# The sheaf's node stage by groups of columns, attention's source row spread by a diagonal, and its last weights applied in the fold

### Which function is being tuned?

```python
# third layer, after the messages of all edges are known
agg = segment_sum(msg, col)                   # with each node's self-loop
lap = elu(agg)
coeff = 1.0 + tanh(epsilons)
x = layernorm(x + (coeff * x - lap))
# fourth layer
e  = leaky_relu(x[src] @ a_src + x[dst] @ a_dst, 0.01)
ex = exp(e - segment_max(e, dst)[dst])
hm = segment_sum(ex[:, None] * x[src], dst) / segment_sum(ex, dst)   # 0 where a node has no edge
h  = concatenate([x, hm], axis=1) @ lin_w.T + lin_b
x  = layernorm(x + relu(h))
```

### What does the change do?

In the node stage each group of four columns has a semaphore of its own for its gathers. The part of the sum that needs no gathered row is formed in a buffer `rest` first, already multiplied by `has` and `dis`; then each group is scaled, added, put through the exponential and centred, with a group's centring behind the next group's first operations. The last weights of attention are loaded in this stage. In attention the shares of sources and destinations are weighted sums over x on VectorE; the sources' share is put on the diagonal of a 128 by 512 buffer and spread to all partitions by a product with ones; ScalarE copies it out twice. x is transposed for a product with its own half of the last weights and the bias row, kept in `base`. Behind the loop the fold multiplies the sums by the other half of the last weights (stacked twice), and `base` is added. The diff, without declarations of attention's buffers and the unchanged lines:

```diff
-    def fold_sums(self, pe):
-        pe.wait_ge(self.summed, NC + 1)
+    def fold_sums(self, pe, weight):
         for c in range(NC):
-            ins = pe.matmul(self.flat[:, F * c:F * c + F], self.sums[:, P * c:P * c + P], self.fold[:, :], start=True, stop=True)
+            if c == NC - 1:
+                pe.wait_ge(self.summed, NC + 1)
+            ins = pe.matmul(self.flat[:, F * c:F * c + F], self.sums[:, P * c:P * c + P], weight, start=True, stop=True)
         ins.then_inc(self.folded, 1)
...
+            "loaded", "dv", "lowered", "grew", "tanhed", "spread_known", "rooted", "weighted"))
+        got = [ph.sem(f"got{g}") for g in range(NG)]
...
+            load_attention_weights(sp, io, keep["att"], weighted)
+            sp.wait_ge(weighted, 16 * ATT_LOADS)
...
                 pool.indirect_dma_start(agg[:, c, :], None, dram["sums"],
-                                        bass.IndirectOffsetOnAxis(keep["last_idx"][:, c:c + 1].bitcast(U32), 0)).then_inc(got, 16)
+                                        bass.IndirectOffsetOnAxis(keep["last_idx"][:, c:c + 1].bitcast(U32), 0)).then_inc(got[c // 4], 16)
...
-            dve.wait_ge(got, 16 * NC)
             for q in range(3):
-                s.do(dve.tensor_tensor(part[:, :, :], edge_rows[:, q:q + 1, :].to_broadcast([P, NC, F]), spread(across[:, q, :]),
+                to = part if q else rest
+                s.do(dve.tensor_tensor(to[:, :, :], edge_rows[:, q:q + 1, :].to_broadcast([P, NC, F]), spread(across[:, q, :]),
                                        ALU.mult))
-                s.do(dve.tensor_tensor(agg[:, :, :], agg[:, :, :], part[:, :, :], ALU.add))
-            s.do(dve.tensor_tensor(agg[:, :, :], agg[:, :, :], spread(has[:, :]), ALU.mult))
-            s.do(dve.tensor_tensor(agg[:, :, :], agg[:, :, :], keep["loops"][:, :, :], ALU.add))
-            s.do(dve.tensor_tensor(agg[:, :, :], agg[:, :, :], spread(keep["dis"][:, :]), ALU.mult))
-            dve.tensor_scalar(low[:, :, :], agg[:, :, :], 0.0, None, ALU.min).then_inc(lowered, 1)
-            s.do(dve.tensor_scalar(agg[:, :, :], agg[:, :, :], 0.0, None, ALU.max))
+                if q:
+                    s.do(dve.tensor_tensor(rest[:, :, :], rest[:, :, :], part[:, :, :], ALU.add))
+            s.do(dve.tensor_tensor(rest[:, :, :], rest[:, :, :], spread(has[:, :]), ALU.mult))
+            s.do(dve.tensor_tensor(rest[:, :, :], rest[:, :, :], keep["loops"][:, :, :], ALU.add))
+            s.mark(dve.tensor_tensor(rest[:, :, :], rest[:, :, :], spread(keep["dis"][:, :]), ALU.mult))
+            s.mark(dve.tensor_tensor(has[:, :], has[:, :], keep["dis"][:, :], ALU.mult))
             dve.wait_ge(tanhed, 1)
             s.do(dve.tensor_scalar(coeff[:, :], coeff[:, :], 2.0, None, ALU.add))
             for d in range(D4):
-                s.mark(dve.tensor_scalar(part[:, :, H16 * d:H16 * d + H16], keep["x"][:, :, H16 * d:H16 * d + H16],
+                s.mark(dve.tensor_scalar(grow[:, :, H16 * d:H16 * d + H16], keep["x"][:, :, H16 * d:H16 * d + H16],
                                          coeff[:, d:d + 1], 1.0, ALU.mult, ALU.add))
             dve.wait_ge(dv, s.n)
-            s.do(dve.tensor_tensor(part[:, :, :], part[:, :, :], agg[:, :, :], ALU.subtract))
-            dve.wait_ge(grew, 1)
-            s.do(dve.tensor_tensor(part[:, :, :], part[:, :, :], grown[:, :, :], ALU.subtract))
-            norm_vector(dve, s, w, 1, part[:, :, :], keep["x"][:, :, :])
+            def each(t, k, n):
+                return t[:, k:k + n].rearrange("p (c o) -> p c o", o=1).to_broadcast([P, n, F])
+            def gathered(g):
+                k, n = 4 * g, len(GROUPS[g])
+                sums = agg[:, k:k + n, :]
+                dve.wait_ge(got[g], 16 * n)
+                s.do(dve.tensor_tensor(sums, sums, each(has, k, n), ALU.mult))
+                s.do(dve.tensor_tensor(sums, sums, rest[:, k:k + n, :], ALU.add))
+                dve.tensor_scalar(low[:, k:k + n, :], sums, 0.0, None, ALU.min).then_inc(lowered, 1)
+                s.do(dve.scalar_tensor_tensor(part[:, k:k + n, :], sums, 0.0, grow[:, k:k + n, :], ALU.max, ALU.subtract))
+            def centre(g):
+                k, n = 4 * g, len(GROUPS[g])
+                m, sq = part[:, k:k + n, :], square[:, k:k + n, :]
+                dve.wait_ge(grew, g + 1)
+                s.do(dve.tensor_tensor(m, m, grown[:, k:k + n, :], ALU.add))
+                s.do(dve.tensor_reduce(mean[:, k:k + n], m, AX.X, ALU.add))
+                s.do(dve.tensor_scalar(mean[:, k:k + n], mean[:, k:k + n], 1.0 / F, None, ALU.mult))
+                s.do(dve.tensor_tensor(m, m, each(mean, k, n), ALU.subtract))
+                s.do(dve.tensor_tensor(sq, m, m, ALU.mult))
+                s.do(dve.tensor_reduce(var[:, k:k + n], sq, AX.X, ALU.add))
+                dve.tensor_scalar(var[:, k:k + n], var[:, k:k + n], 1.0 / F, LN_EPS, ALU.mult, ALU.add).then_inc(spread_known, 1)
+            for g in range(NG):
+                gathered(g)
+                if g:
+                    centre(g - 1)
+            centre(NG - 1)
+            dve.wait_ge(rooted, 1)
+            s.do(dve.reciprocal(rstd[:, :], dev[:, :]))
+            s.mark(dve.scalar_tensor_tensor(keep["x"][:, :, :], part[:, :, :], -1.0, spread(rstd[:, :]), ALU.mult, ALU.mult))
...
         @block.scalar
         def _(act):
             act.wait_ge(loaded, 64)
             act.activation(coeff[:, :], coeff[:, :], ACT.Tanh).then_inc(tanhed, 1)
-            act.wait_ge(lowered, 1)
-            act.activation(grown[:, :, :], low[:, :, :], ACT.Exp).then_inc(grew, 1)
-            norm_scalar(act, w, 1)
+            for g in range(NG):
+                k, n = 4 * g, len(GROUPS[g])
+                act.wait_ge(lowered, g + 1)
+                act.activation(grown[:, k:k + n, :], low[:, k:k + n, :], ACT.Exp).then_inc(grew, 1)
+            act.wait_ge(spread_known, NG)
+            act.activation(dev[:, :], var[:, :], ACT.Sqrt).then_inc(rooted, 1)
+ATT_LOADS = 6
+def attention_weights(ctx, nc):
+    def sb(name, shape):
+        return ctx.enter_context(nc.sbuf_tensor(f"att_{name}", shape, F32))
+    return {"wa": sb("wa", [P, 2, F]), "own": sb("own", [AUG, F]), "mean": sb("mean", [P, F])}
+def load_attention_weights(sp, io, w, weighted):
+    for k in range(2):
+        sp.dma_start(w["wa"][:, k, :], io["L3_gnn_attn_w"][F * k:F * k + F, :].rearrange("f o -> o f").to_broadcast([P, F])).then_inc(weighted, 16)
+    sp.dma_start(w["own"][0:F, :], io["lin_T"][0:F, :]).then_inc(weighted, 16)
+    sp.dma_start(w["own"][F:AUG, :], row(io["L3_gnn_lin_b"])).then_inc(weighted, 16)
+    for k in range(2):
+        sp.dma_start(w["mean"][F * k:F * k + F, :], io["lin_T"][F:P, :]).then_inc(weighted, 16)
 def attention_phase(nc, io, dram, keep, out):
...
+        @block.gpsimd
+        def _(pool):
+            pool.memset(all_ones[:, :], 1.0).then_inc(blank, 1)
+            pool.wait_ge(blank, 1)
+            pool.memset(fT[F:AUG, :], 1.0).then_inc(blank, 1)
         @block.tensor
         def _(pe):
-            for c in range(NC):
-                ins = pe.transpose(flat[0:F, P * c:P * c + P], keep["x"][:, c, :], keep["ident"][:, :])
-            ins.then_inc(turned, 1)
-            pe.wait_ge(loaded, 64)
-            pe.wait_ge(copied, 1)
-            for c in range(NC):
-                pe.matmul(pa[:, 7, c:c + 1], fT[:, P * c:P * c + P], wa[:, 1:2], start=True, stop=True)
-            for k in range(0, NP, SW):
-                m = min(SW, NP - k)
-                ins = pe.matmul(flat[:, k:k + m], wa[:, 0:1].to_broadcast([F, P]), fT[:, k:k + m], start=True, stop=True)
-            ins.then_inc(mm, 1)
-            pe.wait_ge(copied, 2)
-            pe.wait_ge(low_made, 1)
+            for g in range(4):
+                for j, (k, m) in enumerate(GROUPS[g]):
+                    ins = pe.transpose(pa[0:F, 4 + g, P * j:P * j + P], keep["x"][:, k, :], keep["ident"][:, :])
+                ins.then_inc(turned, 1)
+            pe.wait_ge(blank, 1)
+            for g in range(NG):
+                pe.wait_ge(diagonals, g + 1)
+                if g >= 4:
+                    pe.wait_ge(src_out, 2 * (g - 4) + 2)
+                pe.matmul(pa[:, g % 4, 0:P * len(GROUPS[g])], all_ones[:, :],
+                          diagonal[g % 2][:, 0:len(GROUPS[g]), :].rearrange("p k n -> p (k n)"), start=True, stop=True).then_inc(spread_out, 1)
+            for g in range(4, NG):
+                pe.wait_ge(flipped, g - 3)
+                for j, (k, m) in enumerate(GROUPS[g]):
+                    ins = pe.transpose(pa[0:F, g, P * j:P * j + P], keep["x"][:, k, :], keep["ident"][:, :])
+                ins.then_inc(turned, 1)
+            pe.wait_ge(blank, 2)
+            for g in range(NG):
+                pe.wait_ge(flipped, g + 1)
+                if g < 4:
+                    pe.wait_ge(src_out, 2 * min(g + 4, NG - 1) + 2)
+                else:
+                    pe.wait_ge(base_out, g - 3)
```

(122 more changed lines are left out.)

### Where does the old version spend its time?

One profiled execution on the slowest core, in us unless ns is written; L12 is line 12 of the kernel. 1 busy time (PEld: TensorE's weight loads), 2 busy tenths in 40 slices (PEclk: granted clock), 3 DMA queues, 4 the chain that ended last, 5 costly groups with the idle time before them and its releaser, 6 DMA issues. The chain is left out here.

```text
span 4202.6 us, 61591 instructions
## 1 busy us (share of the span) xinstructions
PE 2857.8 (68%) x19390; PEld 2080.7 (50%) x19390; DVE 2985.7 (71%) x5199; ACT 1265.4 (30%) x2083; POOL 1946.8 (46%) x2039
## 2 busy tenths in 40 slices
PE   1355555555525887799999999437677766772697
PEld 1233333333312554566666666226566666662465
DVE  8477777777433888767677677267777777794795
ACT  0111111111202666555455455001111111110384
POOL 6677777777730233200000011277777777752000
PEclk9877777777655888899999999557787778786698
DMA  5366666666613777544244343055656565651352
GB/s 199 92 168 171 168 168 170 172 169 170 146 29 156 280 284 288 198 157 155 109 153 152 116 158 108 20 94 99 118 110 119 114 117 115 120 98 29 110 201 79
DMA packets 735849, 596.87 MB, mean 142 GB/s; under 512 B 484752, under 2 KB 675021, under 8 KB 712197
## 3 DMA queue, kind: packets, MB, share of 16 engines
q1 hardware_dynamic: 462322, 389.84, 32.7%
q0 software_dynamic: 62080, 138.85, 12.1%
q10 hardware_dynamic: 211282, 66.03, 6.5%
HBM read 393.92 MB, written 200.61 MB: 141 GB/s over the span
## 5 line engine op out<-in xcount | busy, mean ns | idle before, releaser
L523 POOL DMA_INDIRECT ms_got_s<-table_src,ms_st_src x782 | 795.2, 1017 | 248.5 <-issue 237.9
L1821 POOL DMA_INDIRECT sh_got_s<-sheaf_src,sh_st_src x782 | 772.4, 988 | 243.3 <-issue 237.7
L1043 PE MATMUL c_pa<-c_esT,c_v 128*64 128x128 f32 (+1 forms) x5000 | 407.3, 290 | 75.7 <-DVE c_esT L1113 62.6
L1099 DVE CUSTOM_DVE_ANT_0 c_xs<-c_pa,c_logs 128x1024 f32<-128x1024 f32 (+1 forms) x400 | 379.7, 967 | 98.2 <-PE c_pa L1308 49.8
L2003 PE MATMUL sh_pin<-ident,sh_term 128*128 128x128 f32 x3200 | 418.1, 298 | 22.9 <-DVEq L1919 22.9
L2003 PEld LDWEIGHTS sh_pin<-ident,sh_term 128*128 128x128 f32 x3200 | 415.7, 215 | 24.5 <-DVEq L1919 24.5
L1232 POOL TENSOR_SCALAR c_variance<-c_moments 128x1 f32<-128x1 f32 x100 | 82.3, 823 | 686.1 <-DVE c_moments L1466 686.0
L1043 PEld LDWEIGHTS c_pa<-c_esT,c_v 128*64 128x64 f32 (+1 forms) x5000 | 281.9, 140 | 217.4 <-issue 120.4
L1025 PE MATMUL c_pa<-ident,c_xs 128*128 128x128 f32 x2500 | 385.3, 295 | 3.7 <-DVE c_res L1420 2.9
L1308 PE MATMUL c_pa<-c_kT,c_q_st 64*128 64x512 f32 (+1 forms) x800 | 346.5, 548 | 31.9 <-DVE c_peaks L1099 31.2
L653 PE MATMUL ms_pc<-ms_hot_l,ms_hot_x 128*125 128x256 bf16 (+1 forms) x1408 | 205.0, 305 | 198.4 <-DVE ms_hot_l L557 198.0
(11 more groups left out here) (371 smaller groups left out, 5122.3 us busy)
## 6 DMA issues: line engine op xcount, KB each, us to landing
c_logs<-logs SPq DMA_DIRECT2D x75, 1562.5 KB, 6.5
prefix<-ms_sums SPq DMA_DIRECT2D x44, 1792.0 KB
logs<-c_logs SPq DMA_DIRECT2D x25, 1562.5 KB, 13.1
at_logs<-logs SPq DMA_DIRECT2D x25, 1562.5 KB, 6.6
runs<-ms_out_t ACTq DMA_DIRECT2D x200, 128.0 KB
sh_cont<-cont SPq DMA_DIRECT2D x100, 256.0 KB
sums<-sh_out_t ACTq DMA_DIRECT2D x100, 256.0 KB
ms_seq<-in_dst_seq SPq DMA_DIRECT2D x200, 64.1 KB
```

What stands on the lines that cost most here:

```text
L523: pool.indirect_dma_start(got_s[u][:, i, q, :], None, dram["table_src"], bass.IndirectOffsetOnAxis(st_src[u][:, i, q:q + 1].bitcast(U32), ...
L1043: ins = pe.matmul(self.pa[lo:lo + F, 7, 0:P], self.v[0:m, k, :], self.esT[0:m, k, :], start=(k < 2), stop=(k >= NC - 2), tile_position=(0, ...
L1099: dve.tensor_tensor_reduce(xs[:, lo:lo + m], scores(b, lo, m), logs[:, lo:lo + m], 1.0, -3e38, ALU.add, ALU.max, self.peaks[:, b:b + 1]).t ...
L1821: pool.indirect_dma_start(got_s[r][:, 4 * i + k, :], None, dram["sheaf_src"], bass.IndirectOffsetOnAxis(st_src[u][:, i, k:k + 1].bitcast(U ...
```

### How long did it take before?

| what | us |
| --- | --- |
| median of 3 runs (lowest, highest) | 4190.84 (4189.48, 4194.54) |
| the profiled execution's own time | 4204.39 |
| its span in the trace | 4202.6 |

### What happened to the run time?

The kernel now needs 1.3% less time.

The changed kernel took 4134.92 us (median of 4 runs, 4131.19 to 4139.97), the kernel before 4192.69 us (4189.48 to 4198.06): a ratio of 0.9869, with a 95% interval of 0.9851 to 0.9886, or 57.8 us less.

What follows compares the result with a forecast made beforehand. The prediction took three serial stretches near the end, where each engine waits for another, as what the change shortens. Gains of 15 + 18 + 20.5 = 53.5 us gave 4137 us, range 4126 to 4151.

Steps and rivals of the forecast that it cites:

- The node stage, forecast 15: After the sheaf loop: work needing no gather goes first, seven groups end later than the gathers, x near 3890; gain 15 us.
- the estimate of 0.42 us for 256 elements: Node stage: a 256-element operation at 0.42 us plus handover, so about 4.3 us a full group, 29 us in all.
- The way to the first score, forecast 18: From x to attention's first score: 38.3 us becomes a chain of about 18, a gain of 19, entered as 18.
- every spreading product at 1.2 GHz: Way to the first score: seven diagonals paced by spreading products, 1.7 us each while the clock is at 1.2 GHz.
- a late first exponential: Attention's start: products with own weights hold ScalarE's first exponential back some 4 us; perhaps 1 us comes through.
- The end, forecast 20.5: Behind the fold: transpose, copy and product, 20.2 us before the next add, go; gain 20, entered as 20.5.
- The way to a slower kernel: Attention loop: TensorE keeps half clock, its 165 us become up to 330, time up to 4287; improbable, slower 0.02.

### Why was the prediction right?

The main cause: three stretches in which the engines worked one after another became shorter, and nothing later gave it back. The trace has 16.9 us in the node stage, 21.3 from the new x to the first score and 20.1 behind the fold, 58.3 together, and the medians fell by 57.8 us, from 4192.69 to 4134.92. The forecast was 4137 us, from gains of 15, 18 and 20.5 us in these three stretches. Its mechanism held in all three. That the time came within 2.1 us of the forecast is in part luck: the gain was forecast 4.3 us too small, and the forecast started from 4190.84 us, the median of before with three runs, which a fourth run raised to 4192.69.

**Each part by itself.** With only the old node stage put back, that stage took 67.98 us, as before, and the kernel 4150.8; with only the old end, the end took 48.77 us and the kernel 4152.25; with only the old way to the scores, that took 38.44 us and the kernel 4150.5. In each, the attention loop lasted 210.35 to 210.49 us, with 210.15 before and 209.64 after the change. By the stages the parts add up: put back one at a time they cost 15.9, 20.9 and 21.9 us, 58.6 together. By the medians they do not: these lay 15.6 to 17.3 us over the changed kernel, 48.8 together, 9 us less than the whole gain. The runs of one kernel spread by 3 to 17 us, and the profiled executions reached the node stage, through code that is the same in all, anywhere from 3819.82 to 3837.23 us. So the sizes of the parts rest on one trace each.

**The node stage, forecast 15, measured 16.9 us.** The step was that VectorE, and no longer the gathers, is the limit once the part without gathered rows is done ahead. It was right. That part ended 21.0 us into the stage (forecast near 21), and the divided work ran from 3846.96 to 3874.6 without a wait for a gather. Its size was 27.6 us, not 29: the estimate of 0.42 us for 256 elements was exact, but a full group of four columns takes 4.14 us (the first operations of two successive groups stand at 3857.12 and 3861.26) rather than 4.3, and the last, of one column, only about 2.5. A stage with the same early part, but with whole-buffer passes behind the last gather, took 58.18 us, so 9.8 us come from the early part and another 7.1 from the division into groups.

**The way to the first score, forecast 18, measured 21.3 us.** This is the term that was sized worst. The forecast took about 18 us for the new chain (a weighted sum, seven diagonals each spread to all partitions by a product, a second sum, a copy), with every spreading product at 1.2 GHz. From the old 38.3 us that leaves 20.3, but it wrote 19, and it took off 1 us more for a late first exponential. The chain took 17.03 us, because the granted clock rose in its midst (the two windows of the changed kernel below, from the new x to 3887 and from there to the first score): the spreading products took 7.79 us, where 1.7 us for each full one would make 10.6. And the exponential was not late: ScalarE waited 3.57 us for VectorE. With the old way put back, where the products with the own weights took 10.90 us, the exponential came 4.6 us after its peak was ready, and the loop was 210.35 us even so.

```profile
3877.00:3887.00 10.00, 8.14 (x22) 4.48 (x23) 6.39 (x7) 4.21 (x8) 2.96 (x2) 0.53 0.82 318
3887.00:3894.00 7.00, 7.00 (x45) 5.20 (x45) 6.13 (x7) 6.47 (x17) 0.00 (x0) 1.00 0.02 6
```

The granted clock, third column from the right, is 0.53 (1.2 GHz nearly throughout) and then 1.00 (2.4 GHz).

**The end, forecast 20.5, measured 20.1 us.** The forecast's text reads 20.2 us off the rows and calls the gain 20; its sum has 20.5. The transposes, the copy and the product with the weights (5.6, 3.5 and 10.7 us when put back) are gone, and one addition of 1.83 us takes the place of another.

**The way to a slower kernel did not occur.** The forecast named one: TensorE would come into the attention loop otherwise than before and keep half its clock there. It had a granted clock of 0.98 over the loop, with 0.96 before. It does come in at the lower clock, as before: in the changed kernel it idles 6.90 us between the products with the own weights and the first chunk, whose first twelve transposes then take 2.82 us, as they did in the kernel before; the same transposes took 1.53 us later in the loop.

```profile
3903.66 2.82 PE L1025 MATMUL at_pa<-ident,at_xs 128*128 128x128 f32 x12 [6.90 <-ACT at_xs L1070]
```

Taking away the products with the own weights did not keep the clock down either: with the old end, TensorE idled 13.56 us before the first chunk and the loop took 210.45 us.

### What carries over to other kernels?

Where an engine waits for a series of gathers, first ask what of its later work needs no gathered row and do that meanwhile; here that gave 9.8 us. Dividing the rest pays as long as the idle time that it fills is longer than what the small operations add: here the divided work took 30.1 us and whole passes 18.6, so division added 11.5 us, but it filled 18.8 us of waiting. A serial chain at the head or the end of a pipelined loop counts in full even in a kernel of 4 ms: look there for work that can be done in the loop's shadow or multiplied into a product that must run anyway.

### What did the runs show of the hardware?

**Gathers slowed by VectorE.** Alone, GpSimd issued a gather every 1.25 us (0.94 us each, 25 of them in 30.9 us). While VectorE ran full-buffer operations with both inputs in SBUF, one every 1.86 us, the gathers fell into the same pace, one every 1.86 us (3833.34, 3835.21 in the changed kernel), and the last was issued 35.4 us into the series instead of 29.95. In the stage with whole passes they returned to 1.25 us as soon as VectorE stood idle (3841.37, 3842.62). This agrees with the Trainium skill, page "SBUF — State Buffer", section "Who interferes with whom", which says that a VectorE instruction with two SBUF inputs contends with a GpSimd instruction that reads SBUF. These gathers take their indices from SBUF; that it is this reading that waits was not tried. In the divided stage the delay cost nothing, since VectorE was the limit. With whole passes behind the last gather it cost 5.9 us: that gather landed 39.5 us into the stage, where it had been 33.6 before.

**The clock on the way into attention.** Over the old way in, with its transposes, one-column products and spreading products of 64 rows, the granted clock was 0.54 (1.2 GHz nearly throughout), though TensorE was busy for 27.19 of its 38.34 us. In the new one it was 0.53 up to 3887 and 1.00 (2.4 GHz) from there, after 16 transposes and the first of the spreading products of 128 rows. The transposes made no difference: without them, in the kernel with the old end, the spreading products took 7.85 us, with them 7.79. With the old way put back, the products with the own weights behind it ran at 0.50 and took 10.90 us; behind the new way the same products took 5.69 us. With the node stage of before ahead of it, the new way came to the full clock sooner still (0.89 over the stretch). What decides it was not tried.
